# A metaformer block with a graph-attention mixture of experts: shorter key lists by folding, and another order of banks and scans

### Which function is being tuned?

```python
h = (x_flat @ W_gat).reshape(M, HEADS, NUM_EXPERTS)
src = concat([edge_index[0], arange(M)]); dst = concat([edge_index[1], arange(M)])
e = leaky_relu(a_src[src] + a_dst[dst], 0.2)
e_max = segment_max(e, dst, num_segments=M)
ee = exp(e - e_max[dst])
denom = segment_sum(ee, dst, num_segments=M)
msg = h[src] * (ee / (denom[dst] + 1e-16))[:, :, None]
agg = segment_sum(msg, dst, num_segments=M).reshape(M, HF) + b_gat
scores = layernorm(agg).reshape(M, HEADS, NUM_EXPERTS).mean(1)
topk_s, topk_i = top_k(scores, 2)
for ei in range(4):                     # all experts are computed, then gated
    out += gate[ei] * (gelu(x @ W1[ei] + b1[ei]) @ W2[ei] + b2[ei])
```

### What was edited?

Keys are now counted downward from a large number, so that absent edges are negative or zero. Instead of chunked sweeps and a sorting merge, the 2048 keys are folded four times (elementwise larger and smaller of two halves); the 128 largest-of-16 and the best 16, 24, 32 and 40 of the smaller halves form an unsorted list of 240, which is exchanged as it is. The clamped keys are folded as 16-bit numbers to 640 in place of 768, inside the exchange at step 15, so their sweeps between the dslot reductions go, and the histogram has 5 blocks in place of 6. Of the 16 pair banks eight are still projected ahead of the exchange, and eight inside, but those ahead are read by themselves now, with no merge around them; features are made before the norms. After the exchange the first two places of each list are copied, and only places 3 to 8 are swept (288 candidates). Of the three scans the first runs before the last one-hot block, the second and third after the flag. Node row parts move into the second merge.

```diff
-CH1, TAKE1 = 128, 24
-CH2, TAKE2 = 128, 40
-CH3, TAKE3 = 128, 48
-W3 = NCH3 * TAKE3
+FOLDS = (1024, 512, 256, 128)
+TAKES = (16, 24, 32, 40)
+LIST = FOLDS[-1] + sum(TAKES)
+TAKE23, TAKE4 = 24, 8
+W2 = 2 * P + TAKE23 + TAKE4
+W3 = 640
-SCAN_BEFORE = (1, 2, 2)
+SCAN_BEFORE = 4
-    BANK_EVERY, BLOCK_EVERY = 2, 2
+    BANK_EVERY, BLOCK_EVERY = 2, 1
+    AT_CLAMPED = 15
...
-        v.scalar_tensor_tensor(work, ktmp, 1.0, plain, ALU.add, ALU.mult).then_inc(keys_ready, 1)
+        v.scalar_tensor_tensor(work, esrc, float(LAST), ktmp, ALU.is_lt, ALU.mult).then_inc(vec, t.up())
+        for n, width in enumerate(FOLDS):
+            source = work if n == 0 else larger_of[n - 1]
+            larger = larger_of[n] if width > FOLDS[-1] else cand1[:, 0:width]
+            a, b = source[:, 0:width], source[:, width:2 * width]
+            v.tensor_tensor(larger, a, b, ALU.max).then_inc(vec, t.up())
+            v.tensor_tensor(smaller_of[n], a, b, ALU.min).then_inc(...)
+            settle()
...
-        compact(work, cand1[:, :], CH1, NCH1, TAKE1, first=lambda: dve.wait_ge(keys_counted, 1))
+        def sweep_keys(r, replace):
+            taken = FOLDS[-1]
+            for n, (take, width) in enumerate(zip(TAKES, FOLDS)):
+                if r < take // 8:
+                    top = cand1[:, taken + 8 * r:taken + 8 * r + 8]
+                    if not replace:
+                        v.max(top, smaller_of[n]).then_inc(vec, t.up())
+                    elif r < take // 8 - 1:
+                        v.match_replace(smaller_of[n], top, smaller_of[n], NONE).then_inc(vec, t.up())
+                taken += take
+            settle()
...
+        for n in range(NX, EARLY):
+            read_bank(n)
...
-        merge(cand1, sent, lambda r: read_bank(NX + read_after.index(r)) if r in read_after else None)
...
-        compact(clamped, ccand, CH3, NCH3, TAKE3, rounds=range(1))
+        def clamped_rest():
...
+            split(hp1, hq1, *halves(left))
+            split(hp2, hq2, *halves(hp1))
+            split(hr, fs, *halves(hq1))
...
+            for r in range(3):
...
+                        v.max(ccand[:, taken + 8 * r:taken + 8 * r + 8], source).then_inc(vec, t.up())
...
+                        v.match_replace(source, ccand[:, taken + 8 * r:taken + 8 * r + 8], source, NONE).then_inc(vec, t.up())
...
-                v.max(coll[:, 8 * k:8 * k + 8], bank[4 + m % 2][:, SLOTS * r:SLOTS * (r + 1)]) \
+                v.max(coll[:, 8 * k:8 * k + 8], bank[4 + m % 2][:, LIST * r:LIST * (r + 1)]) \
...
+            elif m == AT_CLAMPED:
+                clamped_rest()
...
-        compact(coll, cand2[:, :], CH2, NCH2, TAKE2, between=between_rounds)
+        token_scale()
+        by_place = coll.rearrange("p (k c) -> p c k", c=8)
+        third, rest = by_place[:, 2:4, :], by_place[:, 4:8, :]
...
+            elif r == AT_ROWS:
+                node_row_parts()
...
-        compact(clamped, ccand, CH3, NCH3, TAKE3, between=between_sweeps, rounds=range(1, TAKE3 // 8))
+        for h in range(HEADS):
+            dve.wait_ge(weighted, h + 1)
+            v.tensor_reduce(dslot[:, h], segd[:, h % 2].rearrange("p j l -> p l j"), AX.X, ALU.add).then_inc(dslot_done, 1)
...
         for b in range(OHB):
-            for n, at in enumerate(SCAN_BEFORE):
-                if at == b:
-                    scan_part(n)
+            if b == SCAN_BEFORE:
+                scan_part(0)
             onehots(b)
...
         own_scores(t)
+        for n in range(1, len(PARTS) - 1):
+            scan_part(n)
         dve.wait_ge(tails_in, 16 * NC)
```

More of the change, by code:

```diff
@@ L27 @@
 I32 = mybir.dt.int32
+I16 = mybir.dt.int16
 ACT = mybir.ActivationFunctionType
@@ L44 @@
 NONE = -1.0e30
-CH1, TAKE1 = 128, 24
-NCH1 = EC // CH1
-W1 = NCH1 * TAKE1
+FOLDS = (1024, 512, 256, 128)
+TAKES = (16, 24, 32, 40)
+LIST = FOLDS[-1] + sum(TAKES)
 SLOTS = 176
-CH2, TAKE2 = 128, 40
 Y2 = P * 8
-NCH2 = Y2 // CH2
-W2 = NCH2 * TAKE2
+TAKE23, TAKE4 = 24, 8
+W2 = 2 * P + TAKE23 + TAKE4
+EMPTY = float(NODES * NODES)
 RPG = 2
@@ L57 @@
 PENALTY = 2.0 ** 17
-CH3, TAKE3 = 128, 48
-NCH3 = EC // CH3
-W3 = NCH3 * TAKE3
+KEPT3 = 512 + 24 + 8 + 24 + 16 + 8
+W3 = 640
 OHC = 128
@@ L68 @@
 WEIGH_FROM, WEIGH_EACH = 5, 12
-DSLOT_AT = (4, 7, 9, 20)
-MORE_AT = 6
 PARTS = (0, 112, 152, SLOTS)
@@ L105, in build @@
     slot_rows = nc.dram_tensor("slot_rows", (P * SLOTS, ROW), F32, kind="Internal").ap()
-    feat_dram = nc.dram_tensor("feat_dram", (P, FEATS * SLOTS), BF16, kind="Internal").ap()
+    feat_dram = nc.dram_tensor("feat_dram", (P, FEATS * LIST), BF16, kind="Internal").ap()
     state_rows = nc.dram_tensor("state_rows", (NODES, ROW), F32, kind="Internal").ap()
@@ L158, in build @@
     yscratch = stage_a[:, TILES * E:TILES * E + EC]
-    ktmp, plain_src, plain, dst_next = (stage_b[:, n * EC:(n + 1) * EC] for n in range(4))
-    dst_ok = ktmp
+    src_less, ktmp = (stage_b[:, n * EC:(n + 1) * EC] for n in range(2))
+    dst_left, past_last = (stage_b[:, 2 * EC:3 * EC].bitcast(I16)[:, n * EC:(n + 1) * EC] for n in range(2))
+    f1_ = carve(stage_b)
+    larger_of = [f1_(n) if n > FOLDS[-1] else None for n in FOLDS]
+    smaller_of = [f1_(n) for n in FOLDS]
     b1_ = carve(stage_b)
@@ L170, in build @@
     gath = carve(stage_c)(SLOTS, ROW)
-    c1_ = carve(stage_c)
-    c1_(4 * RPG * SLOTS)
+    c1b_ = carve(stage_c, BF16)
+    feats = c1b_(FEATS, LIST)
+    turned_feats = c1b_(P // RPT, LIST)
+    c1_ = carve(stage_c[:, FEATS * LIST:SLOTS * ROW])
     coll = c1_(Y2)
[L174 to L177, removed]
+    keyi = carve(stage_c[:, FEATS * LIST:], I32)(5, LIST)
     clamped = carve(stage_c[:, SLOTS * ROW:6400])(EC)
+    assert FEATS * LIST + 5 * LIST <= SOMETIMES[0] * ROW
     c2_ = carve(stage_c[:, SLOTS * ROW:6400])
@@ L253, in build @@
     ccand = stats[:, 0:W3]
+    low16, high16 = clamped.bitcast(I16), work.bitcast(I16)
+    left = low16[:, 0:EC]
+    hp1, hq1 = high16[:, 0:1024], high16[:, 1024:2048]
+    hp2, hq2, hr = (high16[:, 2048 + 512 * n:2560 + 512 * n] for n in range(3))
+    hx, hq3, hx1 = low16[:, 3072:3584], low16[:, 3584:3840], low16[:, 3840:4096]
+    hm, hn = high16[:, 0:256], high16[:, 256:512]
+    hb, hz = (high16[:, 512 + 128 * n:640 + 128 * n] for n in range(2))
+    fy, fx2, fc, fw = clamped[:, 0:512], clamped[:, 512:768], clamped[:, 768:896], clamped[:, 896:1024]
+    fs = clamped[:, 1024:1536]
+    CLAMPED_TAKES = ((fc, 24), (fw, 8), (fx2, 24), (fy, 16), (fs, 8))
     cidx = work[:, W3:2 * W3].bitcast(I32)
@@ L256, in build @@
     hi16, lo16 = work[:, 2 * W3:5 * W3 // 2].bitcast(BF16), work[:, W3:3 * W3 // 2].bitcast(BF16)
-    cand1 = sb("cand1", [P, W1])
-    sent = sb("sent", [P, SLOTS])
+    cand1 = sb("cand1", [P, LIST])
     senti = sb("senti", [P, 3, SLOTS], I32)
-    cand2 = cand1
-    assert W2 <= W1
+    cand2 = sb("cand2", [P, W2])
     recv = sb("recv", [P, SLOTS])
@@ L302, in build @@
     vec, act_, pe_, pool_ = sem("vec"), sem("act"), sem("pe"), sem("pool")
-    x_in, edges_in, comp_in, params_in = sem("x_in"), sem("edges_in"), sem("comp_in"), sem("params_in")
+    x_in, src_in, edges_in, comp_in, params_in = (sem(n) for n in ("x_in", "src_in", "edges_in", "comp_in", "params_in"))
     pp_in = [sem(f"pp_in{n}") for n in range(P // GT)]
@@ L312, in build @@
         sem("sigmoided"), sem("bank_read")
-    scratch_free = sem("scratch_free")
+    limits_set, src_shifted, keys_folded = (
+        sem(n) for n in ("limits_set", "src_shifted", "keys_folded"))
     masked_ab, bdc_ready, blocks_done, nb_centered, nb_squared, nb_sumsq, nb_std, nb_ready = (
@@ L387, in build @@
     EARLY = NX + NCP + 8
-    BANK_EVERY, BLOCK_EVERY = 2, 2
[L389 to L394, removed]
+    BANK_EVERY, BLOCK_EVERY = 2, 1
+    AT_CLAMPED = 15
+    AT_TURN_AB, AT_BLOCKS, AT_SUM, AT_CENTER, AT_SUMSQ, AT_SCALE, AT_TURN_NB = 17, 18, 28, 31, 34, 38, 40
+    AT_LAS = (42, 44, 46, 48)
+    AT_UPDATE = (44, 46, 48, 50)
+    AT_TOKENS, AT_TOKEN_SQUARES = 52, (55, 56)
+    AT_ROWS = 8
     INDEX_FIRST = 32
@@ L400, in _ @@
     def _(sp):
+        sp.dma_start(esrc, edges[0].rearrange("(p c) -> p c", p=P)).then_inc(src_in, 16)
         sp.dma_start(edst, edges[1].rearrange("(p c) -> p c", p=P)).then_inc(edges_in, 16)
-        sp.dma_start(esrc, edges[0].rearrange("(p c) -> p c", p=P)).then_inc(edges_in, 16)
         sp.dma_start(xin[:, :, :], x.rearrange("a i j e -> (a i) j e")).then_inc(x_in, 16)
+        for dst, src in loads[len(loads) // 2 + 3:]:
+            sp.dma_start(dst, src, allow_slow_non_contiguous=True).then_inc(params_in, 16)
         sp.dma_start(tiles[:, XT:XT + CT, :],
@@ L409, in _ @@
                          pp[0, GT * n:GT * (n + 1), :, :].rearrange("i k e -> k i e")).then_inc(pp_in[n], 16)
-        for dst, src in loads[len(loads) // 2 + 3:]:
-            sp.dma_start(dst, src, allow_slow_non_contiguous=True).then_inc(params_in, 16)
         sp.wait_ge(feats_ready, 1)
@@ L450, in _ @@
         t = Tally(pool_)
```

(191 more changed lines are left out.)

### What does the profiler show before the change?

The page is one execution under the profiler, slowest core; times in us unless marked ns, Lnnn a source line. Parts: engine busy times, 40 slices in busy tenths (PEclk is TensorE's granted clock), DMA queues, the critical chain, the costliest instruction groups (busy, mean ns, idle before and its releaser), DMA issues. The chain is left out here.

```text
span 693.3 us, 4407 instructions
## 1 busy us (share of the span) xinstructions
PE 290.8 (42%) x1195; PEld 169.2 (24%) x1195; DVE 441.6 (64%) x1112; ACT 156.0 (23%) x304; POOL 282.7 (41%) x289
## 2 busy tenths in 40 slices
PE   0027796596738702212111111144074673799000
PEld 0012264483424200000000000011053452476000
DVE  6997879879799966111262111189999970550897
ACT  0715533121022506122130031268000000000100
POOL 9766591001000677777776776000000177100053
PEclk9999859697655955555555555556555555555555
DMA  9910000100000000001100111000001111000001
GB/s 231 218 26 0 0 1 1 42 1 1 0 0 24 8 10 10 10 10 10 10 11 9 10 10 9 0 0 0 0 1 79 46 11 10 2 1 0 1 0 61
DMA packets 28701, 15.20 MB, mean 22 GB/s; under 512 B 24020, under 2 KB 27172, under 8 KB 28164
## 3 DMA queue, kind: packets, MB, share of 16 engines
q1 hardware_dynamic: 20836, 11.96, 6.9%
q0 software_dynamic: 6608, 2.82, 4.6%
q10 hardware_dynamic: 1232, 0.13, 0.2%
HBM read 10.93 MB, written 3.96 MB: 21 GB/s over the span
## 5 line engine op out<-in xcount | busy, mean ns | idle before, releaser
L545 POOL DMA_INDIRECT stage_c<-node_rows,senti x160 | 151.1, 945 | 115.6 <-DVE senti L1339 65.5
L961 PE MATMUL bank<-stage_a 128*128 128x128 bf16 x384 | 99.7, 435 | 59.3 <-DVE stage_a L1418 44.1
L961 PEld LDWEIGHTS bank<-stage_a 128*128 128x128 bf16 x384 | 67.8, 178 | 90.9 <-DVE stage_a L1418 45.3
L561 POOL DMA_INDIRECT stage_c<-slot_rows,taili x32 | 30.2, 944 | 131.4 <-DMA slot_rows<-stage_c 122.0
L936 PE MATMUL bank<-xnT,w1s 64*128 64x512 f32 x64 | 29.4, 1013 | 120.4 <-ACT hid L717 47.2
L1418 DVE TENSOR_TENSOR stage_a<-bank,bdc 128x8192 bf16<-128x8192 bf16 x12 | 52.5, 4423 | 32.6 <-remote 29.7
L1083 DVE MATCH_REPLACE8 stage_c<-stats,stage_c 128x128 f32<-128x128 f32 x80 | 21.9, 284 | 53.2 <-issue 53.2
L1073 DVE MAX8 stats<-stage_c 128x8 f32<-128x128 f32 x96 | 23.2, 295 | 44.0 <-DVE stats L1073 23.7
L737 ACT ACTIVATE stage_a<-stage_a,rows 128x176 f32<-128x176 bf16 x128 | 44.2, 432 | 31.0 <-DVE stage_a L1363 23.3
L1302 DVE MAX8 stage_c<-bank 128x8 f32<-128x176 f32 x128 | 34.9, 333 | 7.3 <-PE bank L896 6.9
L1394 DVE TENSOR_REDUCE dslot<-stage_a 128x176 f32<-128x5632 f32 x4 | 38.6, 9646 | 1.1 <-issue 1.1
(11 more groups left out here) (331 smaller groups left out, 694.9 us busy)
## 6 DMA issues: line engine op xcount, KB each, us to landing
stage_a<-in_L_conv_protein_pair SPq DMA_DIRECT2D x8, 512.0 KB, 7.9
stage_c<-node_rows,senti POOLq DMA_INDIRECT x160
stage_c<-in_L_ffn_edge_index SPq DMA_DIRECT2D x2, 1024.0 KB, 6.8
slot_rows<-stage_c SPq DMA_DIRECT2D x1, 1344.0 KB, 4.6
xin<-in_x SPq DMA_DIRECT2D x1, 1024.0 KB, 12.4
out<-xin SPq DMA_DIRECT2D x2, 352.0 KB, 2.7
stage_c<-slot_rows,taili POOLq DMA_INDIRECT x32
slot_rows<-stage_c SPq DMA_DIRECT2D x1, 480.0 KB, 2.5
```

What stands on the lines that cost most here:

```text
L545: g.indirect_dma_start(out=gath[:, l, :], out_offset=None, in_=node_rows[:, :], in_offset=bass.IndirectOffsetOnAxis(ap=locali[:, 2, l:l + ...
L561: g.indirect_dma_start(out=agg_in[:, j, :], out_offset=None, in_=slot_rows[:, :], in_offset=bass.IndirectOffsetOnAxis(ap=taili[:, j:j + 1] ...
L961: mm = p_.matmul(pair_ps, high[:, :, c], low[:, :, c], start=(b == 0 and c == 0), stop=(b == OHB - 1 and c == PAIRS - 1))
```

### How fast was the old version?

| what | value |
|---|---|
| time, median of 3 | 690.37 us (686.91 to 691.64) |
| the profiled execution | 695.39 us, span 693.3 us |
| PE, DVE, ACT, POOL busy | 290.8, 441.6, 156.0, 282.7 us |
| granted TensorE clock, mean | 0.618 |
| node gathers issued on POOL | 228.45 to 429.7 us |
| first one-hot of the histogram | 497.8 us |
| end of the histogram | 640.25 us |

### What happened to the run time?

The changed kernel takes 37,653 us (median of 10 runs, 37,639 to 37,664) against 692.65 us before: 54.4 times as long (95% interval 54.31 to 54.55). Its profile has 188,175 instructions.

What follows compares the result with a forecast made beforehand. Bounds: DVE in selection and exchange, instruction issue during POOL's node-row gathers, then TensorE's histogram. Histogram ending 71 us earlier, less 64 us given back, nets about 5 us faster: 686 us, range 668 to 705.

Steps and rivals of the forecast that it cites:

- case for slower: Whole kernel: 702 us if the longer exchange shifts the gathers and one-hots start only near 492 us; slower had chance 0.25.
- 5 us faster: Whole kernel: the net of gains and give-backs, about 5 us faster; faster had chance 0.38, same 0.37.
- MAX8 over 240 instead of 176 keys: In the exchange: about 0.07 us more per MAX8, 128 times, 9 us in all.
- The folded clamped keys: Inside the exchange: handling them there costs about 14 us.
- The stretch before the exchange: PE busy 29.8 of 34.0 us, so dropping the merge saves little; moving features and first clamped sweep gives some 12 us.
- Gathers were to start within a few microseconds of before: After the exchange: a smaller compaction, but node rows inside the merge, leave the gathers' start within a few microseconds of before.
- The first one-hot: Start of the one-hots ahead of the histogram: 476 us instead of 498.
- the feed-forward and the weighing run late whatever DVE does: During the gathers: PE gets only 32 matmuls into 90 us, so the FFN and the weighing behind it run late.
- what DVE loses: Before the one-hots: clamped sweeps, 21.9 us of replacing beside 53.2 us of idle, leave DVE.
- a wait that ACT no longer has: In the weighing: its 23.3 us wait for the segments is no longer lost.
- The histogram was to end 71 us earlier: End near 569 instead of 640 us: one block fewer saves 16 us, and tail gathers no longer cut PE off.
- 64 us given back: Behind the flag: second and third scans (17 us), their store (2 us) and 32 tail gathers (about 45 us) lie bare.

### Why was the prediction wrong?

**The main cause.** The cut lists of the folded clamped keys are too short for this edge list: 21 of 49,244 clamped edges find no place (9 in the list of 24, 3 in the list of 8, 9 in the list of 16), the flag that counts missing edges is set, and the general loop over 2048 columns runs, 18.0 us per step, 36,937 us in all. With these three lists lengthened to 32, 16 and 24 and nothing else changed the kernel took 715.8 us. With the limit of the flag raised to 21.5 it took 720.6 us, with 20.5 it took 37,620 us. And the kernel before, with its first compaction cut from 24 to 16 keys per chunk, took 37,753 us.

**The step that failed.** The prediction forecast 686 us (668 to 705) as a sum of stages up to the flag and of the ending behind it, and its strongest case for slower was 702 us. It treated the flag as a moment in time, behind which the second and third scans now stand, and never as a branch: the general loop stood in its sum at nothing, without a reason, and measured 36,937 us. The diff changed every size on which that branch depends (places per list), while the page before could show no line of it, since it did not run. A sum from the rows of a profile has no term for a path that the profiled run did not take; the code had one, `If(flag > 0)` with a loop of 2048 steps of gather, compute and store.

**Without the loop it would still have been wrong.** The kernel with longer lists, 715.8 us, is 1.026 times the kernel before (interval 1.018 to 1.034), where the sum said 5 us faster. The prediction's case for slower, 702 us, named what happened here: a longer exchange shifts the gathers, the feed-forward gains nothing, and the one-hots start late. It had them start at 492 us; they started at 507 us. Term by term, against the profile of that kernel:

- MAX8 over 240 instead of 176 keys was to cost 9 us more: right, 44.1 us after 34.9 us. The folded clamped keys were to cost about 14 us inside the exchange: right, 13.3 us in the trace of the changed kernel (144.9 to 158.3 us).
- The stretch before the exchange was taken as bound by PE, so that only the features and the sweep moved out of it give something, 12 us: the first MAX8 of the exchange came at 116.5 instead of 129.95 us, close to the forecast. Perhaps some 7 us more were in reach, which was not tried: the first key operation now waits for a value made on ACT, which issues loads until 14.0 us. On the DVE timeline it comes at 17.44 us, and before at 9.87 us:

```profile
17.44 2.29 DVE L1057 SCALAR_TENSOR_TENSOR stage_b<-stage_c,stage_b 128x2048 f32<-128x2048 int32 x1 [11.38 <-ACT stage_b L640]
...
9.87 1.30 DVE L1058 TENSOR_SCALAR stage_b<-stage_c 128x2048 f32<-128x2048 int32 x1 [3.92 <-DMA stage_c<-in_L_ffn_edge_index]
```

- Gathers were to start within a few microseconds of before: wrong by some 10. The exchange took 101 us (116.5 to 217.7) where the 69 us of before (129.95 to 199.0) and the two terms of 9 and 14 us gave 92; DVE waited for PE longer in it, 16.2 instead of 6.9 us, as the group of its MAX8 shows (line, names, shapes | busy us, mean ns | idle before, released by):

```profile
L1355 DVE MAX8 stage_c<-bank 128x8 f32<-128x240 f32 x128 | 44.1, 401 | 16.7 <-PE bank L894 16.2
```

  and with the node rows inside the merge the first gather came at 241.2 us instead of 228.45 us. On the timeline of POOL:

```profile
241.20 1.09 POOL L547 DMA_INDIRECT stage_c<-node_rows,senti  x1 [67.31 <-DMA node_rows<-rows]
```

- The first one-hot was put at 476 us instead of 498: wrong, it came at 507.3 us (513.3 in the run with the limit of 21.5, 514.7 in the changed kernel), and this is the term that turned the sign. The prediction had said that the feed-forward and the weighing run late whatever DVE does, and then counted all the same on what DVE loses and on a wait that ACT no longer has. Both came: DVE ran nothing between 290 and 430 us, and the weighing had no idle time in front of it, where 23.3 us stood before. But now DVE waits for the weighing in front of its four score reductions, 33.1 us in place of 1.1 (the groups with longer lists, then before):

```profile
L735 ACT ACTIVATE stage_a<-stage_a,rows 128x176 f32<-128x176 bf16 x128 | 43.7, 446 | 0.0
L1460 DVE TENSOR_REDUCE dslot<-stage_a 128x176 f32<-128x5632 f32 x4 | 38.6, 9638 | 33.1 <-ACT stage_a L735 33.1
...
L1394 DVE TENSOR_REDUCE dslot<-stage_a 128x176 f32<-128x5632 f32 x4 | 38.6, 9646 | 1.1 <-issue 1.1
```

  The weighing is done in groups of 12 between the feed-forward steps. These began later, at 235.5 instead of 218.3 us, because the exchange ended later, and went at one per 33.6 us while gathers ran (273.1, 306.7, 340.3 us and so on). When the slow stretch was over, 68 of 128 weighings were left instead of 44. On the timeline of ACT, the first group of these and the last, with longer lists and then before:

```profile
464.02 4.08 ACT L735 ACTIVATE stage_a<-stage_a,rows 128x176 f32<-128x176 bf16 x12
494.86 2.82 ACT L735 ACTIVATE stage_a<-stage_a,rows 128x176 f32<-128x176 bf16 x8
...
454.22 4.08 ACT L737 ACTIVATE stage_a<-stage_a,rows 128x176 f32<-128x176 bf16 x12
476.74 2.78 ACT L737 ACTIVATE stage_a<-stage_a,rows 128x176 f32<-128x176 bf16 x8
```

  So the last score reduction could start only at 497.7 us, where before the weighing was done at 479.5 us and DVE itself was 9 us behind.
- The histogram was to end 71 us earlier, with 64 us given back behind it: it ended at 599.4 us, 41 us earlier, the missing 30 being those of the first one-hot. Behind it 113.5 us followed instead of 53: 60 us given back, close to the 64 (17 us of scans, as said, and 43.4 us in which DVE stood for the store and the 32 tail gathers, put at 47). With the scans put back among the one-hots 53 us followed, the histogram ended 34 us later, and the kernel took 688.1 us: the placing of the scans alone cost about 27 us.

What stays open: why engines issue so slowly during the gathers; no run here tried it.

### What carries over to other kernels?

Where a kernel has a fast path with lists of fixed length and a slow path behind a flag, read first whether the change alters a length, and count the actual data against each one: 21 elements of 49,244 decided here between 716 and 37,653 us. A profile prices only the path that ran; list the branches that it shows no line of, and give each a price and a chance. Work that is moved behind the end of a long stage frees that stage, but whatever hangs on it afterwards (here a store and 32 gathers of 1.25 us) then lies bare: compare both ends, not the stage. And where a profile says that an engine is held up by something else, taking work off that engine is worth only what the hold-up leaves.

### What did the runs show of the hardware?

The general loop is a chain of short pieces: 2048 steps of 18.0 us, with no engine busy for more than 31% of the span. In a step the last of three gathers takes 2.9 us from issue to landing and the store 2.1 us, in series with the computation. DMA makes 27% of the chain that ended last, DVE 22%, issue 20%, PE 15%.

The Trainium skill, page "DMA: Bandwidth & Descriptors", section "Anatomy of one DMA — SWDGE (gpsimd) path", puts the fixed cost of one such DMA at about 2 us, most of it the wait until the last byte is confirmed. The trace agrees for the store, 2.1 us; the gather, of 128 rows of 96 bytes, took 2.9 us, 0.9 us more than that.

While POOL issues indirect gathers, one per 1.25 us, other engines can come to issue slowly. In the kernel with the scans put back PE had gaps of up to 2.4 us between matmuls that otherwise follow each other in 0.25 us, from 585 to 605 us, with the tail gathers issued from 560.9 to 599.6 us: the first 24 us of gathers passed without a gap (70 matmuls from 567.4 to 585.2 us), and the gaps went on for some 5 us after the last. The kernel before shows the same, with tail gathers from 551.7 us and gaps from 576.4 us. In the kernel with the scans behind the flag, whose histogram met no gathers, its matmuls ran without such gaps. What holds the issue up was not tried.
